# Group norm's mean subtracted in the value weights and the first states instead of in every round

## What was changed

The value weights `wvv` now come in transposed, in two halves, into `kT` and `gT`, which are free at the start. Before the first `low`, TensorE multiplies each 128x128 block by `centre` into the banks `spare`, and ACT copies the four results to `big["wvv"]`; the first `proj_v` waits for them. In each round ACT takes the mean over 16 values off the four chunks of `s0` (step `state`: Copy with a sum, then Identity with a bias), and `first` on POOL waits for that. The step `mean` is gone from TensorE; on ACT, `square` reads `att` from SBUF, and there is no copy back. `headb` is loaded apart and it and `centre` lie in `rT`. The four orders are changed throughout (those of POOL and DVE are not shown).

```diff
@@ -118,42 +118,42 @@
 
 
 PE_ORDER = """
-low_rank.2+1 spread.14+2 tdecay.0+1 turn_c.0 proj_k.0+1 turn_c.1 spread.15+2 decay.0+1 turn_x.0 reduce.6+2 proj_v.0+1
-proj_r.0+1 turn_x.1 spread.0+1 reduce.7+2 decay.1+1 spread.1+1 mean.1+2 low_rank.4+1 spread.2+1 var.0+2 query.0
-proj_r.1+1 key.0 rstd.0+2 rstd.1+2 value.0 spread.3+1 score.0 proj_g.0+1 score.2 proj_v.1+1 query.1 proj_g.1+1
-turn_p.0 reduce.0+1 spread.4+1 turn_p.1 score.4 out.0+2 turn_p.2 turn_p.3 reduce.1+1 score.6 spread.5+1 values.0
-out.1+2 turn_p.4 turn_p.5 spread.6+1 score.8 proj_k.1+1 turn_p.6 turn_p.7 flip.0 spread.7+1 score.10 share.0
-spread.8+1 turn_p.8 values.1 score.12 turn_p.9 turn_m.0+2 turn_p.10 reduce.2+1 score.14 turn_p.11 turn_m.1+2
-project.0 spread.9+1 values.2 turn_p.12 turn_p.13 ffn_k.0+2 turn_p.14 flip.1 turn_p.15 reduce.3+1 share.1 values.3
-spread.10+1 project.1 ffn_k.1+2 ffn_r.0+2 spread.11+1 ffn_r.1+2 turn_n.0 turn_n.1 reduce.4+1 spread.12+1 ffn_v.0+2
-low.0 ffn_v.1+2 spread.13+1 low_rank.0 mean.0+1 reduce.5+1
+reduce.5+2 spread.13+2 low_rank.2+1 spread.14+2 tdecay.0+1 turn_c.0 turn_c.1 proj_k.0+1 spread.15+2 decay.0+1
+proj_v.0+1 turn_x.0 proj_r.0+1 reduce.6+2 spread.0+1 decay.1+1 reduce.7+2 turn_x.1 low_rank.4+1 spread.1+1 var.0+2
+proj_r.1+1 spread.2+1 query.0 rstd.0+2 rstd.1+2 key.0 value.0 score.0 proj_g.0+1 spread.3+1 score.2 proj_v.1+1
+query.1 proj_g.1+1 turn_p.0 reduce.0+1 spread.4+1 score.4 turn_p.1 out.0+2 turn_p.2 turn_p.3 reduce.1+1 spread.5+1
+score.6 out.1+2 turn_p.4 values.0 spread.6+1 score.8 turn_p.5 proj_k.1+1 turn_p.6 turn_p.7 flip.0 spread.7+1 score.10
+share.0 turn_p.8 values.1 spread.8+1 score.12 turn_p.9 turn_m.0+2 turn_p.10 score.14 reduce.2+1 turn_p.11 turn_m.1+2
+project.0 spread.9+1 values.2 turn_p.12 turn_p.13 ffn_k.0+2 turn_p.14 flip.1 turn_p.15 share.1 values.3 reduce.3+1
+spread.10+1 project.1 ffn_r.0+2 ffn_k.1+2 spread.11+1 ffn_r.1+2 turn_n.0 turn_n.1 reduce.4+1 spread.12+1 ffn_v.0+2
+low.0 ffn_v.1+2 low_rank.0
 """
 
 ACT_ORDER = """
-turn_c.0 turn_x.0 turn_c.1 decay.0+1 proj_v.0+1 turn_x.1 proj_r.0+1 decay.1+1 mean.1+2 proj_r.1+1 query.0 key.0
-proj_g.0+1 proj_v.1+1 score.0 score.1 score.2 proj_g.1+1 query.1 turn_p.0 turn_p.1 score.3 turn_p.2 score.4 turn_p.3
-score.5 score.6 turn_p.4 turn_p.5 score.7 proj_k.1+1 turn_p.6 turn_p.7 flip.0 score.8 score.9 share.0 score.10
-turn_p.8 turn_p.9 score.11 turn_m.0+2 turn_p.10 score.12 turn_m.1+2 score.13 turn_p.11 score.14 score.15 turn_p.12
-turn_p.13 ffn_k.0+2 flip.1 turn_p.14 turn_p.15 share.1 ffn_r.0+2 ffn_k.1+2 turn_n.0 turn_n.1 ffn_r.1+2 low.0 mean.0+1
-tdecay.0 proj_k.0
+tdecay.0+1 turn_c.0 proj_k.0+1 square.0+2 turn_c.1 proj_v.0+1 decay.0+1 turn_x.0 proj_r.0+1 decay.1+1 turn_x.1
+square.1+2 proj_r.1+1 state.1+1 query.0 state.2+1 key.0 score.0 proj_g.0+1 score.1 proj_v.1+1 score.2 state.3+1
+query.1 score.3 turn_p.0 proj_g.1+1 turn_p.1 score.4 turn_p.2 turn_p.3 score.5 turn_p.4 score.6 score.7 turn_p.5
+proj_k.1+1 turn_p.6 turn_p.7 flip.0 score.8 share.0 score.9 score.10 turn_p.8 turn_p.9 turn_m.0+2 turn_p.10 score.11
+score.12 score.13 turn_m.1+2 turn_p.11 score.14 score.15 turn_p.12 turn_p.13 ffn_k.0+2 flip.1 turn_p.14 turn_p.15
+share.1 state.0 ffn_k.1+2 ffn_r.0+2 ffn_r.1+2 turn_n.0 turn_n.1 low.0
 """
...
@@ -213,10 +213,9 @@
         rows = sb("rows", [3 * E + P])
         bo_r, gam_r, bet_r, bv_r = (rows[:, 0:E], rows[:, E:2 * E], rows[:, 2 * E:3 * E], rows[:, 3 * E:])
         cols = sb("cols", [NCOL])
-        consts = sb("consts", [P + P + P + 2 + 56])
-        ident, meanb, headb = consts[:, 0:P], consts[:, P:2 * P], consts[:, 2 * P:3 * P]
-        centre = headb
-        parity, ebase = consts[:, 3 * P:3 * P + 2], consts[:, 3 * P + 2:3 * P + 58]
+        consts = sb("consts", [P + P + 2 + 56])
+        ident, meanb = consts[:, 0:P], consts[:, P:2 * P]
+        parity, ebase = consts[:, 2 * P:2 * P + 2], consts[:, 2 * P + 2:2 * P + 58]
         sel = sb("sel", [4, P], F32R)
         ublk = sb("ublk", [NC, P])
         bsel = sb("bsel", [NC, P])
...
@@ -233,9 +232,12 @@
         prev, prev2, prev3 = sb("prev", [NC, NB, 2]), sb("prev2", [NC, NB]), sb("prev3", [NC, NB])
         least, rsum, rinv = sb("least", [SCORES, 4]), sb("rsum", [SCORES, 4]), sb("rinv", [NB, 4 * HALF])
         stats, aggr, rstd = sb("stats", [3, NB, 6]), sb("aggr", [3, NB, 2]), sb("rstd", [3, NB])
+        junk, less_s = sb("junk", [NB, HD]), sb("less_s", [NC, NB])
         th, low_b = sb("th", [T]), sb("low_b", [T])
         rT, kT, gT = sb("rT", [NC, T]), sb("kT", [NC, T]), sb("gT", [NC, T])
         v_hi, v_lo = sb("v_hi", [NC, T], F32R), sb("v_lo", [NC, T], F32R)
+        headb, centre = rT[:, 0, 0:P], rT[:, 0, P:2 * P]
+        wv_rows = [t[:].rearrange("p c n -> p (c n)").rearrange("p (c n) -> p c n", c=2) for t in (kT, gT)]
         ws = sb("ws", [NC, NB, L])
         st = sb("st", [SLOTS, DU * T])
         rk, dg = sb("rk", [2, T]), sb("dg", [2, T])
...
@@ -279,6 +281,7 @@
 
         bank = {n: ctxs.enter_context(nc.psum_tensor(f"bank{n}", [P, 512], F32)) for n in (0, 1, 2, 3, 4, 7)}
         pair = ctxs.enter_context(nc.psum_tensor("bank_pair", [P, 2, 2 * T], F32))
+        spare = [bank[7][:], pair[:, 0], pair[:, 1], bank[7][:]]
         filled = {n: sem(f"bank{n}_filled") for n in bank}
         emptied = {n: sem(f"bank{n}_emptied") for n in bank}
 
...
@@ -378,7 +383,7 @@
 
         sg = ctx.rearrange("(g b) l e -> g b (l e)", b=NB)
 
-        W_COUNT = [3 * 16, 4 * 16, 9 * 16, 7 * 16]
+        W_COUNT = [4 * 16, 4 * 16, 10 * 16, 7 * 16]
 
         block = ctxs.enter_context(nc.Block())
 
...
@@ -460,7 +466,9 @@
             wload(2, low2[2 * MAA:3 * MAA, :], w["w2"][P:P + MAA, :])
             wload(2, low2[0:DEC, :], w["dw2"])
             wload(2, dw1[:], w["dw1"].rearrange("(c p) n -> p c n", p=P))
-            for n in ("wr", "wkk", "wvv", "wg"):
+            for half in range(2):
+                wload(2, wv_rows[half], w["wvv"][half * T:half * T + T].rearrange("(c p) n -> p c n", p=P))
+            for n in ("wr", "wkk", "wg"):
                 wload(2, big[n][:], w[n].rearrange("(c p) n -> p c n", p=P))
             wload(3, stf[:, 0:4 * P].rearrange("p (m n) -> p m n", m=4), w["sel"])
             wload(3, bsel[:], w["bsel"])
...
@@ -613,9 +621,20 @@
                         last = tr(ps[:, o:o + P], lnb[:, b, c * P:(c + 1) * P], ident)
                 last.then_inc(full, 1)
 
+            def centre_value_weights():
+
+                for e in range(NC):
+                    if e == 3:
+                        pe.wait_ge(centred_v, 1)
+                    for c in range(NC):
+                        last = mm(spare[e][:, c * P:(c + 1) * P], wv_rows[c // 2][:, c % 2, e * P:(e + 1) * P], centre,
+                                  start=True, stop=True)
+                    last.then_inc(turned_v, 1)
+
             def low(g, _):
                 if first_group(g):
                     pe.wait_ge(loaded_w[2], W_COUNT[2])
+                    centre_value_weights()
                 pe.wait_ge(mixed0.sem, mixed0.after(g, NC))
                 ps, full = x_bank(("low", 0), g)
                 for c in range(NC):
...
@@ -664,6 +683,8 @@
 
                 def step(g, p):
                     pe.wait_ge(mixed.sem, mixed.after(g, 2 * k + 2))
+                    if first_group(g) and name == "proj_v" and p == 0:
+                        pe.wait_ge(centred_v, NC)
                     ps, full = x_bank((name, p), g)
                     for q in range(2):
                         c = 2 * p + q
...
@@ -717,13 +738,6 @@
                                       stop=m == 1 and k == 1)
                 last.then_inc(summed.sem, 1)
 
-            def mean(g, p):
-                pe.wait_ge(emptied[XB.of(("readout", 2 * p + 1))], XB.through(("readout", 2 * p + 1), g))
-                ps, full = y_bank(("mean", p), g)
-                for q in range(2):
-                    last = mm(ps[:, q * T:(q + 1) * T], centre, att[:, 2 * p + q, :], start=True, stop=True)
-                last.then_inc(full, 1)
-
             def var(g, _):
 
...
@@ -869,6 +883,10 @@
                 last.then_inc(free, 1)
 
             def low(g, _):
+                if first_group(g):
+                    for e in range(NC):
+                        act.wait_ge(turned_v, e + 1)
+                        fn(big["wvv"][:, e, :], spare[e], ACT.Copy).then_inc(centred_v, 1)
                 ps, free = x_full(("low", 0), g)
...
@@ -919,12 +937,23 @@
                 fn(gth[:, 2 * p:2 * p + 2].rearrange("p c b t -> p (c b t)"), ps[:], ACT.Tanh,
                    scale=0.5).then_inc(gate_th.sem, 1)
 
-            def mean(g, p):
-                ps, free = y_full(("mean", p), g, through("ffn_r", NB - 1, back=1))
+            def square(g, p):
+
+                hold(act, emptied, g, through("readout", 2 * p + 1))
+                hold(act, filled, g, through("ffn_r", NB - 1, back=1))
                 both = slice(2 * p, 2 * p + 2)
-                ps = ps[:].rearrange("p (c n) -> p c n", c=2)
```

(54 more changed lines are left out.)

## The program it belongs to

```python
r = (x5[:, :, 3] @ Wr.T).reshape(b, l, H, S)
k = (x5[:, :, 0] @ Wk.T).reshape(b, l, H, S)
v = (x5[:, :, 2] @ Wv.T).reshape(b, l, H, S)
g = jax.nn.silu(x5[:, :, 4] @ Wg.T)
s0 = state[:, (2 + S) * i + 2:(2 + S) * (i + 1)].reshape(b, H, S, S)
def step(s, rkvw):
    r_t, k_t, v_t, w_t = rkvw
    a = k_t[:, :, :, None] * v_t[:, :, None, :]
    out = jnp.einsum('bhk,bhkd->bhd', r_t, u * a + s)
    return (a + w_t[:, :, :, None] * s, out)
_, outs = jax.lax.scan(step, s0, xs)
a4 = jnp.moveaxis(outs, 0, 1).reshape(b, l, H, S)
m = jnp.mean(a4, axis=-1, keepdims=True)
var = jnp.mean((a4 - m) ** 2, axis=-1, keepdims=True)
att = ((a4 - m) * jax.lax.rsqrt(var + EPS)).reshape(b, l, E) * gn_w + gn_b
x = x + att * g @ Wo.T
```

## Where the time went without the edit

| | |
|---|---|
| median of 3 runs | 2467.63 us (2464.93 to 2467.68) |
| profiled execution, its time / its span | 2467.93 us / 2466.1 us |
| PE (TensorE matmul) busy | 2285.7 us, 93% |
| PEld (weight load, overlaps PE) busy | 1568.3 us, 64% |
| DVE (VectorE) busy | 2167.2 us, 88% |
| ACT (ScalarE) busy | 941.4 us, 38% |
| POOL (GpSimd) busy | 573.0 us, 23% |
| mean granted TensorE clock | 0.967 of full speed |

### Its profile

How to read it: one execution, slowest core, us unless ns; L and a number is a source line. 1 busy time by engine, 2 the same in 40 slices (tenths; PEclk the granted TensorE clock), 3 DMA queues, 4 the chain that set the end, 5 groups by cost and what they waited for, 6 DMA issues and landing times. The chain is left out here.

```text
span 2466.1 us, 41267 instructions
## 1 busy us (share of the span) xinstructions
PE 2285.7 (93%) x14144; PEld 1568.3 (64%) x14144; DVE 2167.2 (88%) x5337; ACT 941.4 (38%) x3169; POOL 573.0 (23%) x762
## 2 busy tenths in 40 slices
PE   4697999999999999999999999999999999999876
PEld 3374766757676675757667575766757676675643
DVE  1458999999999999999999999999999999999993
ACT  2524262433526243352624335262433526243111
POOL 1122213131221313122131312213131221313100
PEclk8788999999999999999999999999999999999977
DMA  7000001010010101001010100101010010100000
GB/s 253 20 10 11 20 10 38 1 38 10 11 38 10 38 1 39 9 10 38 11 38 1 39 9 11 38 10 38 1 38 10 10 38 11 37 2 27 1 18 9
DMA packets 48415, 61.56 MB, mean 25 GB/s; under 512 B 20208, under 2 KB 25968, under 8 KB 48208
## 3 DMA queue, kind: packets, MB, share of 16 engines
q1 hardware_dynamic: 48208, 58.93, 7.6%
HBM read 42.14 MB, written 16.78 MB: 24 GB/s over the span
## 5 line engine op out<-in xcount | busy, mean ns | idle before, releaser
L1131 DVE TENSOR_TENSOR_SCAN st<-ws,st 128x256 f32<-128x256 f32 x1024 | 624.8, 675 | 10.4 <-POOL st L985 10.3
L842 ACT ACTIVATE probs_or_mixes<-probs_or_mixes,least 128x128 f32<-128x128 f32 x1024 | 396.6, 397 | 25.6 <-DVE least L1078 25.0
L1120 DVE TENSOR_TENSOR st<-bank_pair,kT 128x1016 f32<-128x1016 f32 x256 | 309.7, 1210 | 40.7 <-PE bank_pair L692 38.7
L1141 DVE TENSOR_TENSOR st<-st,rT 128x1024 f32<-128x1024 f32 x256 | 327.2, 1279 | 2.8
L1078 DVE CUSTOM_DVE_ANT_0 probs_or_mixes<-bank,nmask 128x128 f32<-128x128 f32 x1024 | 228.9, 284 | 54.2 <-PE bank L560 32.8
L1015 POOL TENSOR_TENSOR rstd<-rstd,mhalf 128x1 f32<-128x1 f32 x96 | 80.0, 833 | 697.6 <-DVE rstd L1160 697.6
L1009 POOL TENSOR_TENSOR probs_or_mixes<-probs_or_mixes 128x512 f32<-128x512 f32 x160 | 184.8, 1179 | 245.4 <-DVE probs_or_mixes L1203 245.4
L692 PE MATMUL bank_pair<-v_hi,sel 32*128 32x256 f32 x1024 | 183.8, 340 | 48.4 <-DVE st L1120 48.4
L985 POOL COPY st<-s 128x8 f32<-128x8 f32 x256 | 83.8, 340 | 621.1 <-issue 607.6
L842 ACT ACTIVATION_READ_ACCUMULATOR probs_or_mixes<-probs_or_mixes,least 128x1 f32 x1024 | 201.1, 196 | 0.0
L692 PEld LDWEIGHTS bank_pair<-v_hi,sel 32*128 32x128 f32 x1024 | 108.5, 186 | 129.3 <-DVE st L1120 69.0
(11 more groups left out here) (137 smaller groups left out, 4182.4 us busy)
## 6 DMA issues: line engine op xcount, KB each, us to landing
cin<-in_ctx SPq DMA_DIRECT2D x16, 512.0 KB, 3.9
xin<-in_x SPq DMA_DIRECT2D x16, 512.0 KB, 3.8
x<-xin SPq DMA_DIRECT2D x16, 512.0 KB, 4.1
keep<-x SPq DMA_DIRECT2D x16, 512.0 KB, 3.6
out<-keep SPq DMA_DIRECT2D x32, 256.0 KB, 2.0
wo<-in_wo SPq DMA_DIRECT2D x2, 1024.0 KB, 11.6
nmask<-in_mask SPq DMA_DIRECT2D x16, 128.0 KB, 4.0
wq<-in_wq SPq DMA_DIRECT2D x1, 1024.0 KB, 10.7
```

The lines of the kernel that those rows point to most:

```text
L842: last = fn(pr[:, n % 4, j, :], pr[:, n % 4, j, :], ACT.Exp, bias=least[:, n, j:j + 1], scale=-1.0, accum_out=rsum[:, n, j:j + 1])
L1120: tt(dst, src, over(kv, DU, 1), ALU.mult).then_inc(outer.sem, 1)
L1131: last = nc.vector.tensor_tensor_scan(v, ws[:, c].rearrange("p b t -> p (b t)"), v, 0.0, ALU.mult, ALU.add)
L1141: tt(v, v, over(rT[:, u // PER, :], DU, 1), ALU.mult).then_inc(weighed.sem, 1)
```

## Measured

The edit saved 3.0% of the run time.

| | before | after |
|---|---|---|
| median | 2467.27 us (2464.93 to 2467.68) | 2393.45 us (2389.86 to 2394.00) |
| ratio, 95% interval | | 0.970 (0.9683 to 0.9716) |
| start: up to the first output projection of the recurrent block | 324.0 us | 308.3 us |
| the 15 rounds from there to the last one's | 2097.5 us | 2038.0 us |
| what follows | 44.6 us | 45.8 us |

A forecast was written before the change was run, and what follows sets the result against it. It took TensorE as the bound in steady rounds, with VectorE close behind limiting the gain. From 2467.6 us it took 29 (sixteen rounds) and 2 (last rounds) and added 3 (start): about 2440 us, range 2424 to 2458.

The forecast's parts named there:

- TensorE sets the pace: Steady rounds: TensorE, busy 139.52 of 144.00 us at full clock, is the limit, with VectorE close behind at 135.71.
- 1.9 to 2.3 us a round as lost work: TensorE in each round: work lost with the four centring matmuls, which hold it 2.23 us, allowing for overlap of neighbouring matmuls.
- VectorE's waits will grow and take some of it back, 1.8 us a round: Steady rounds: VectorE, busy 134.8 of about 141 us, limits the gain to 1.8 us a round, 29 us over sixteen.
- I charge 3 us: Start: sixteen 128x128 products and four copies, near an 8.88 us gap in which TensorE waits, add 3 us.
- The shorter chain saves 2 us in the last rounds: Last rounds, where TensorE is busy 84.29 of 122 us: the shorter chain saves some 2 us more.
- The state steps as the danger: ACT, ahead of query and key copies: 5 to 6 us; if TensorE waits 3 us a round, 2485 us; slower 0.07.

## Review

### Why the prediction was wrong

The kernel went from 2467 to 2393 us; the forecast was 2440 us. The direction and the engine that sets the pace were right, the size was not.

**The main cause.** The change is two changes that need each other: work taken from TensorE, and step lists made for what is left. The removal alone, in the old lists, took 2462 us, 3 us less than the kernel before measured beside it (2465 us). The new lists alone, with the old work, took 2436 us with the centring matmuls beside their former neighbours and 2479 us with them a few steps off (behind `proj_k.0` and `low_rank.4` on TensorE). Both together take 2393 us. So of 74 us only 3 come from the removal as long as the lists stay, and 43 once they are new.

**Why the removal alone gives next to nothing.** TensorE and VectorE wait for each other once in every unit of the scan (16 units a round): TensorE's `spread` writes the values of the next unit into the bank that VectorE's `outer` of this one must have read. In the old lists two steps made VectorE late at two such places. One is `keep_row`, two small copies on VectorE just ahead of `outer`; the other is `first.8` on POOL, which stood behind a step that waited for VectorE while VectorE's scan waited for `first.8`. TensorE waited 0.92 and 1.32 us there, 2.28 us a round on average. With the centring matmuls gone and the old lists kept, both waits stood at least as long as before (0.93 and 1.32 us) in every steady round whose clock did not fall, and such a round shortened by only 1.2 us, from 143.4 to 142.2 us. Then TensorE's clock took that back: from the fourth round to the tenth each had two stretches of 3.4 us at half clock, one of them right behind the first of these waits, and took 143.2 to 143.5 us. Moving just the two late steps brought the kernel from 2462 to 2428 us: the waits fell to 0.28 us a round, a round at full clock to 140.6 us, and the half-clock stretches to four of the first 13 rounds. That half of the placement's value is shown, though not how it divides between the two steps. The other 35 us, of which 12 lie in the start, come with the rest of the new lists, and which moves bring them was not isolated.

Point by point:

- *"TensorE sets the pace"* was right: it was busy 139.5 of 143.9 us a round, and is busy 137.3 of 139.6 us now.
- *"1.9 to 2.3 us a round as lost work"* was right: TensorE's busy time fell by 2.14 us a round.
- *"VectorE's waits will grow and take some of it back, 1.8 us a round"* is the step that failed. The round fell by 4.3 us. VectorE's idle time shrank, from 8.8 to 5.3 us a round, and TensorE's from 4.4 to 2.2 us. The forecast read the limit off the busy sums of the two engines (VectorE 134.8 of about 141 us); much of the idle time came from particular late steps, and the diff moved them. Even with the old lists kept VectorE's waits did not grow (about 7.2 us idle in a round at full clock, 8.4 before); TensorE's did, from 4.3 to 5.1 us. The new placement had no term in the sum, though the trace of before already showed the waits at those places and what came ahead of them, and the new lists move just these steps.
- *"I charge 3 us" for the start* was wrong in sign: it became 15.6 us shorter. Without the sixteen products and the four copies the new kernel took 2394.6 us, the same within the noise, so they are free; with the new lists and the old work the start was already 12.6 us shorter. It is the lists too.
- *"The shorter chain saves 2 us in the last rounds"* did not come: what follows the last output projection's start took 45.8 us instead of 44.6.
- *The state steps as the danger, 5 to 6 us on ACT and up to 3 us a round of waiting* did not come about (the 3 us in sixteen rounds on top of 2440 us would be 2488 us, where 2485 us was written). ACT has time to spare: it is busy 62.0 us of a round, 3.6 us of it with these steps, and without them the kernel took 2397 us, no less.
- The clock was left out of the forecast, since the rows of before had it at full in a steady round. Two kernels show that it is not safe there. With the removal alone TensorE was busy 140.0 us a round, more than before, with 2.1 us less to do. With the old work in the new lists and the centring matmuls in the worse of the two places, TensorE waited 0.98 us ahead of the half-clock stretches, and the same matmuls took it 142.2 us a round instead of 139.5.

### What to carry to other kernels

Where two engines are each over 90% busy and run fixed lists, read the idle time of the first by place, once per round, and go back from each wait to what made the other engine late; a forecast that takes a new order as neutral leaves out a term as large as the work itself. Price a removal and the lists separately, and never judge a removal in lists that were made for the old work: here that gave 3 us where 43 were to be had with the new lists. Keep small bookkeeping copies away from the stretch just ahead of a hand-over, and keep a step that another engine waits for from standing behind one that waits for that engine.

### What the runs showed of the hardware

- A copy of eight values a partition on VectorE took 1.18 to 1.20 us in each of the 16 rounds at its old place, and 0.17 us at its new one. In each of the 16 rounds it began 0.1 us after a POOL addition of 128x512 values from SBUF and ended 0.03 us after it (1098.29 to 1099.48 us in one round, the addition 1098.19 to 1099.45 us). At its new place no POOL instruction ran beside it. The change did the reverse to another copy of this shape (last_stage<-prev): before, it took 0.17 us in all rounds but one, with POOL idle; in the kernel after it takes 0.69 to 0.71 us in 15 of 16 rounds, beginning 0.25 us after a POOL instruction and ending 0.03 us after it. Before and after (durations in ns: least, median, most):

```profile
L1281 DVE COPY last_stage<-prev x16: 166/168/696, 342.1 to 2433.4; 128x8 f32<-128x8 f32 x16
L1309 DVE COPY last_stage<-prev x16: 170/705/710, 326.9 to 2359.3; 128x8 f32<-128x8 f32 x16
```

  That POOL holds the copy up is read from these times; no run moves the POOL instruction alone. It agrees with the Trainium skill, "SBUF — State Buffer", section "Who interferes with whom": VectorE and GpSimd share one pair of SBUF ports, and of a copy in a two-port mode and a GpSimd instruction the later one waits for the whole of the other.
- TensorE's granted clock fell to half behind waits of under 1 us, in rounds in which it was idle for 3.3 to 3.8 us in all. Such a wait stood in the kernel before at the same place (0.92 us), and there the clock fell in 2 of the first 13 rounds; with the centring matmuls gone from the old lists (0.94 us) it fell there in 9 of 13. It also fell with no such wait at all: with two of the four centring matmuls put back in the old lists, it fell at 1002.40 us for 6.8 us, when TensorE had been busy 13.30 of the 13.40 us before, at the end with matmuls of 32 or 64 rows or 32 columns. So a wait alone does not decide it, and what does stays open.
